# Twelve-block decoder on one core: layer norm statistics taken by the block ahead, one root per norm

### What is the reference?

```python
def _layernorm(x, axis=-1, eps=1e-05):
    m = jnp.mean(x, axis=axis, keepdims=True)
    v = jnp.var(x, axis=axis, keepdims=True)
    return (x - m) / jnp.sqrt(v + eps)

x = x + _L0_attn_ref(_layernorm(x), ...)
x = x + _L0_xattn_ref(..., _layernorm(x), ctx_2048)
x = x + _L0_ffn_ref(_layernorm(x), ...)
...
x = x + _L3_ffn_ref(_layernorm(x), ...)
```

### Which lines change?

A new helper, `row_stats`, is called by DVE right behind the residual additions of ten stages: the three that use `attention`, the two `bit_ffn`, `l1_xattn`, `l2_attn`, `l2_ffn`, `l3_attn` (in its last round over the heads) and `l3_xattn`. It takes `bn_stats` of the tiles just added and `bn_aggr` of those of the call before. The norm behind such a stage aggregates what the last call left, takes one Ln and one Exp for all 16 tiles, one product for the mean, and shares each chunk two tiles to two between DVE and ACT (`DT` = 2). `l0_xattn` has no such call, and the norm behind it, like the first of the program, is as before. ACT's table of Ln and Exp is no longer loaded at the head of each norm and stage where it is still there; `bit_ffn` and `l2_ffn`, which use another, load it at their end.

```diff
+def row_stats(g, dve, tiles):
+
+    dve.drain()
+    for t in g.known[-1] if g.known else []:
+        dve.bn_aggr(g.mv[:, t, :], g.st[:, t, :])
+    for t in tiles:
+        dve.bn_stats(g.st[:, t, :], g.X[:, t, :])
+    g.known.append(list(tiles))
...
 def layer_norm(nc, g, tag, step=1, turned=True, early=None):
...
+    known, g.known = g.known, []
...
+        DT = 2 if known else 1
...
+                def factors():
+                    for t in known[-1]:
+                        dve.bn_aggr(mv[:, t, :], st[:, t, :])
+                    dve.drain().then_inc(stats_ready, NCH)
+                    dve.wait_ge(rstd_ready, n0 + NCH)
+                    dve.scalar_tensor_tensor(nm[:, :], mv[:, :, 0], -1.0, rs[:, :], ALU.mult, ALU.mult)
+                    dve.drain().then_inc(nm_ready, NCH)
...
+                    for t in range(t0, t0 + DT):
+                        last = dve.tensor_scalar(g.XN[:, t, :], g.X[:, t, :], mv[:, t, 0:1], rs[:, t:t + 1], ALU.subtract, ALU.mult)
+                    last.then_inc(xd_ready, 1)
...
-                act.preload_act_table_set("natural_log_exp_and_others")
+                if not known:
+                    act.preload_act_table_set("natural_log_exp_and_others")
...
-                    for t in range(i * TPC + 1, (i + 1) * TPC):
+                    for t in range(i * TPC + DT, (i + 1) * TPC):
...
+                if known:
+                    act.wait_ge(stats_ready, n0 + NCH)
+                    act.activation(rs[:, :], mv[:, :, 1], ACT.Ln, bias=g.eps[:, 0:1])
+                    act.drain()
+                    act.activation(rs[:, :], rs[:, :], ACT.Exp, scale=-0.5).then_inc(rstd_ready, NCH)
+                    normal(0)
+                    normal(1)
+                    normal(2)
...
# attention
                     dve.tensor_tensor(flat(g.X[:, i:i + 1, :]), flat(g.X[:, i:i + 1, :]), pm[:, 0:D], ALU.add).then_inc(pm_free, 1)
+                    row_stats(g, dve, [i])
...
# bit_ffn
                     dve.scalar_tensor_tensor(x, py[:, :], ys[:, t:t + 1], x, ALU.mult, ALU.add).then_inc(y_added, 1)
+                    row_stats(g, dve, [t])
...
# l2_attn
                         dve.tensor_tensor(xv, xv, out.rearrange("p (k d) -> p k d", d=D), ALU.add).then_inc(free, 1)
+                        row_stats(g, dve, [x0, x0 + 1])
...
# l3_attn
+                        if o // NCH == NKH - 1:
+                            row_stats(g, dve, range(o % NCH * TPC, (o % NCH + 1) * TPC))
```

More of the change, by code:

```diff
@@ L94, in _ @@
             pool.memset(g.eps[:, :], LN_EPS)
+def row_stats(g, dve, tiles):
[5 more added lines that the diff above has]
+    g.known.append(list(tiles))
 def layer_norm(nc, g, tag, step=1, turned=True, early=None):
     awaited, g.awaited = g.awaited, None
+    known, g.known = g.known, []
+    assert not known or sorted(sum(known, [])) == list(range(NT))
     with ExitStack() as ctx:
@@ L103, in layer_norm @@
         g.norms, g.turns = g.norms + 1, g.turns + (1 if turned else 0)
+        DT = 2 if known else 1
         used, g.used = g.used, []
-        st = s.sb("st", [P, NT, 6])
-        mv = s.sb("mv", [P, NT, 2])
+        st, mv = g.st, g.mv
         rs = s.sb("rs", [P, NT])
@@ L131, in stats @@
                     last.then_inc(stats_ready, 1)
-                def normal(i):
[L134 to L138, removed]
+                def factors():
[5 more added lines that the diff above has]
+                    dve.drain().then_inc(nm_ready, NCH)
+                def normal(i):
+                    tiles, t0 = slice(i * TPC, (i + 1) * TPC), i * TPC
+                    if not known:
+                        dve.wait_ge(rstd_ready, n0 + i + 1)
+                        dve.scalar_tensor_tensor(nm[:, tiles], mv[:, tiles, 0], -1.0, rs[:, tiles], ALU.mult, ALU.mult).then_inc(nm_ready, 1)
+                    for t in range(t0, t0 + DT):
+                        last = dve.tensor_scalar(g.XN[:, t, :], g.X[:, t, :], mv[:, t, 0:1], rs[:, t:t + 1], ALU.subtract, ALU.mult)
+                    last.then_inc(xd_ready, 1)
                 def copy(i):
@@ L143, in copy @@
                         dve.tensor_copy(g.XT[:, 1, i * CH:(i + 1) * CH], pt[:, i, 1, :])
[L145 to L151, removed]
+                if known:
+                    factors()
+                    normal(0)
+                    normal(1)
+                    normal(2)
+                else:
+                    stats(0)
+                    stats(1)
+                    normal(0)
+                    stats(2)
+                    normal(1)
+                    stats(3)
+                    normal(2)
                 copy(0)
@@ L177, in copy @@
                         act.activation(g.XT[:, 0, i * CH:(i + 1) * CH], pt[:, i, 0, :], ACT.Copy)
[L179 to L185, removed]
+                if known:
+                    act.wait_ge(stats_ready, n0 + NCH)
+                    act.activation(rs[:, :], mv[:, :, 1], ACT.Ln, bias=g.eps[:, 0:1])
+                    act.drain()
+                    act.activation(rs[:, :], rs[:, :], ACT.Exp, scale=-0.5).then_inc(rstd_ready, NCH)
+                    normal(0)
+                    normal(1)
+                    normal(2)
+                else:
+                    rstd(0)
+                    rstd(1)
+                    normal(0)
+                    rstd(2)
+                    normal(1)
+                    rstd(3)
+                    normal(2)
                 copy(0)
@@ L1343, in add @@
                     dve.tensor_tensor(g.X[:, t:t + 2, :], g.X[:, t:t + 2, :], py[:, :, :], ALU.add).then_inc(y_added, 1)
+                    row_stats(g, dve, [t, t + 1])
                 for n in range(NCH + 1):
@@ L1959, in _ @@
                         last.then_inc(done, 1)
+                        row_stats(g, dve, range((2 * h + i) * TPC, (2 * h + i + 1) * TPC))
 def l3_attn(nc, g, a):
@@ L2752, in added @@
                     dve.tensor_tensor(group(g.X, i), group(g.X, i), group(g.XN, i), ALU.add)
+                    row_stats(g, dve, range(i * TPC, (i + 1) * TPC))
                 states(0)
@@ L2992, in build_program @@
         g = Core()
-        g.used, g.norms, g.turns = [], 0, 0
+        g.used, g.norms, g.turns, g.known = [], 0, 0, []
         s = Scope(nc, g, ctx, "core")
@@ L2998, in build_program @@
         g.CT = s.sb("CT", [P, DC, TOK])
+        g.st = s.sb("st", [P, NT, 6])
+        g.mv = s.sb("mv", [P, NT, 2])
         g.ident = s.sb("ident", [P, P])
```

### What does the profiler show before the change?

The page is one execution under the profiler, slowest core; times in us unless marked ns, Lnnn a source line. Parts: engine busy times, 40 slices in busy tenths (PEclk is TensorE's granted clock), DMA queues, the critical chain, the costliest instruction groups (busy, mean ns, idle before and its releaser), DMA issues. The chain is left out here.

```text
span 4815.0 us, 142985 instructions
## 1 busy us (share of the span) xinstructions
PE 4134.3 (86%) x62044; PEld 2706.1 (56%) x62052; DVE 3237.9 (67%) x6019; ACT 2128.8 (44%) x3774; POOL 1514.5 (31%) x1605
## 2 busy tenths in 40 slices
PE   8527886677777887997999999999999999779999
PEld 6415654323325664443677777777777777445555
DVE  7897734788897787744677777777777777531111
ACT  3545533654444554322555555555555555221111
POOL 1001200198893220000344433443334433212222
PEclk9868987889889998998999999999999999789999
DMA  1000000133341001001000000000001000031111
GB/s 34 19 27 11 2 12 20 59 119 122 118 141 42 2 2 33 20 0 40 12 24 21 21 21 24 22 21 21 21 22 26 21 17 4 8 125 54 50 53 44
DMA packets 72967, 175.11 MB, mean 36 GB/s; under 512 B 14578, under 2 KB 27892, under 8 KB 69748
## 3 DMA queue, kind: packets, MB, share of 16 engines
q1 hardware_dynamic: 72340, 165.96, 11.1%
HBM read 163.04 MB, written 2.88 MB: 34 GB/s over the span
## 5 line engine op out<-in xcount | busy, mean ns | idle before, releaser
L1684 POOL TENSOR_TENSOR ssm_ub<-ssm_dtu,ssm_bcn 128x512 f32<-128x512 f32 x256 | 324.5, 1294 | 305.0 <-DMA ssm_bcn<-ssm_bct 302.6
L2437 POOL TENSOR_TENSOR dn_eb<-dn_ee,dn_cc 128x512 f32<-128x512 f32 x64 | 66.7, 1042 | 1043.4 <-DVE dn_cc L2551 1043.4
L2977 DVE TENSOR_TENSOR moe_hh<-moe_si,moe_pu 128x512 f32<-128x512 f32 x104 | 71.4, 687 | 450.6 <-PE moe_pu L2866 444.3
L2481 DVE SCALAR_TENSOR_TENSOR core_XN<-dn_bA,dn_w,core_XN 128x504 f32<-128x504 f32 (+2 forms) x384 | 280.6, 731 | 44.0 <-ACT core_XN L2318 24.0
L1583 ACT ACTIVATE ssm_da<-core_XN,ssm_al 128x504 f32<-128x504 f32 x240 | 163.2, 683 | 254.0 <-DVE ssm_ph L1751 169.4
L2144 PE MATMUL dn_bA<-core_XT,dn_w 128*128 128x512 f32 x512 | 259.3, 630 | 18.7 <-DVE core_XN L2481 13.4
L2910 ACT ACTIVATE moe_si<-moe_pg 128x512 f32<-128x512 f32 x104 | 62.1, 597 | 467.1 <-PE moe_pg L2866 467.1
L2929 POOL TENSOR_TENSOR moe_hw<-moe_hh,moe_cb 128x512 f32<-128x512 f32 x100 | 126.4, 1264 | 451.3 <-DVE moe_hh L2977 393.2
L1570 PE MATMUL ssm_py<-ssm_hc,core_ident 128*128 128x512 f32 x352 | 201.0, 674 | 65.0 <-DVE ssm_hc L1755 34.9
L2276 PE MATMUL dn_po<-dn_wo,dn_cT 128*128 128x256 f32 x1024 | 242.3, 390 | 3.3 <-issue 2.2
L1751 DVE TENSOR_TENSOR_SCAN ssm_ph<-ssm_da,ssm_ub 128x512 f32<-128x512 f32 x168 | 205.0, 1220 | 30.0 <-POOL ssm_ub L1684 17.1
(11 more groups left out here) (521 smaller groups left out, 10450.2 us busy)
## 6 DMA issues: line engine op xcount, KB each, us to landing
ssm_bcn<-ssm_bct SPq DMA_DIRECT2D x128, 512.0 KB, 3.7
dn_cb<-dn_cum SPq DMA_DIRECT2D x32, 512.0 KB, 4.8
dn_w<-in_dn_w SPq DMA_DIRECT2D x32, 388.0 KB, 3.3
moe_cb<-moe_rows SPq DMA_DIRECT2D x64, 192.0 KB, 2.8
moe_w<-in_moe_w SPq DMA_DIRECT2D x26, 384.0 KB, 9.8
moe_cb<-moe_rows SPq DMA_DIRECT2D x64, 128.0 KB, 3.0
dn_wo<-in_dn_w SPq DMA_DIRECT2D x16, 256.0 KB, 5.1
moe_cb<-moe_rows SPq DMA_DIRECT2D x64, 64.0 KB, 2.6
```

The costliest lines, as they stand in the source:

```text
L1684: pool.tensor_tensor(ub[u % NUB][:, :], dtu[q % 2][:, c, :], bcn[i % NB][:, 0, :], ALU.mult).then_inc(ub_ready, 1)
L2481: last = dve.scalar_tensor_tensor(dst[:, :, n:S], src[:, :, 0:S - n], w[i // NCH % 2][:, at:at + 1], dst[:, :, n:S], ALU.mult, ALU.add)
```

### How long did it take before?

| what | value |
|---|---|
| time, median of 3 | 4816.47 us |
| time of the profiled execution | 4816.8 us |
| its span | 4815.0 us |
| PE busy | 4134.3 us (86%) |
| DVE busy | 3237.9 us (67%) |
| ACT busy | 2128.8 us (44%) |
| POOL busy | 1514.5 us (31%) |
| mean granted TensorE clock | 0.936 |

### What was predicted before the run?

With nothing overlapping between stages, each norm's whole length was taken to be on the path. Norm savings less statistics costs, 46 - 9 - 18 - 8 - 5 = 6 us saved, gave 4810 us, 8 times in 10 between 4790 and 4829.

### Did it help?

The edit hardly moved the run time (-0.3%).

The changed kernel takes 4805.52 us (median of 10 runs, 4800.26 to 4822.23), the kernel before 4822.2 us in the same comparison (median of 10). One run of the kernel before took 11938.01 us, and one of the experiment with the norm in its old order 13468.83 us; the ratios leave out such slow runs. The ratio is 0.997 with a 95% interval of 0.9959 to 0.998, so 0.3% faster, about 14 us. The prediction was 4810 us, within 4790 to 4829, from a kernel before of 4816.47 us.

The account below looks back on a forecast made before the run.

Parts of the forecast that it names:

- A norm's whole length is on the path, since nothing overlaps between stages: Between two stages: nothing overlaps, so a norm's whole length, 14.7 us for one with transposes, is on the path.
- 4.2 us for each norm with transposes, 6 for one without, 46 in all: Ten changed norms: 4.2 us saved in each of eight with transposes, 6 us in each of two without; 46 us.
- Statistics left at a stage's end, 9 us: Stage ends, all exposed: 0.5 us in three attentions, 1.0 in two stages of pairs, 1.9 in three of fours; 9 us.
- The quantised feed-forwards pay 0.55 us a tile in both, 18 us: Both quantised feed-forwards: DVE never waits, so 16 tiles add 0.55 us each in both stages; 18 us.
- 8 us for the attentions, 5 for the scan stage: Inside stages: DVE has room in three attentions, charged 8 us; the scan stage, DVE and POOL nearly full, 5 us.
- the strong counter-case: Attention chains carry every statistic, 16 x 0.55 us in each of three stages: 26 us in place of 8, giving 4828 us.
- The table loads give nothing: ACT's table loads lay beside DVE's and PE's work, so dropping them gives nothing.

### Why was the prediction right, and which steps of it missed?

The cause of the measured 0.3%: with the statistics at hand the blocks behind ten norms start 43 us sooner in all, and having them at hand costs 34 us, 9.5 of them at the stages' ends and the rest inside the stages. With the statistics taken behind the additions but every norm left as it was, the kernel was 34 us slower than before (4852.59 against 4818.28 us, ratio 1.007, 1.0057 to 1.0082). From that kernel to the changed one the time between a stage's last addition and the next block's start falls from 188.3 to 145.1 us in all; by the ratios the two kernels are 48 us apart. No part pays without the others: with the statistics moved and the norm in its old order the ratio was 0.9993 (0.9981 to 1.0005), with the new order but the statistics taken at the head of the norm 1.0017 (1.0008 to 1.0027), and with both but ACT's table loads back 0.9991 (0.9982 to 1.0001).

The forecast was 6 us saved, from 46 us in the norms less 40 for the statistics, and 14 were measured. That 4810 us came within 5 us of the measured 4805.5 is in part luck, as the kernel before was 6 us slower in this comparison than in the runs that the forecast started from; and the range of 4790 to 4829 us took in no change at all and a loss. Step by step:

- **A norm's whole length is on the path, since nothing overlaps between stages.** This step failed at three of ten norms. The next block's loads are issued by SyncE during the norm, and they run beside it. Ahead of the last block those are 26 weight loads at 0.67 us each, 17.4 us, and all engines wait for the last issue; there the work from the last addition to the norm's end became 2.35 us shorter and the block started 1.6 us later, since the statistics of the last four tiles delay the first issue. With 22 of them issued in the block itself the time from the last addition to the block's start fell from 21.0 to 12.2 us; the ratio was 0.9961, for 0.997, in intervals that overlap. Two more blocks, the cross blocks of levels 2 and 3, now wait for their loads to land (the last one was issued 0.1 us before the norm's end, and the first product came 3.2 us after it); there the gains over the kernel before were 1.8 and 1.4 us. The Trainium skill, "Perfetto Trace Analysis", section "Optimizing DMA Performance", names the issuing engine's sequencer as a bound of its own, visible as a track solid with DMA slices that are not data movement; SyncE's single row of 26 issues in 17.4 us ahead of the last block is that picture.
- **4.2 us for each norm with transposes, 6 for one without, 46 in all.** The sum came out near (43 us, against the kernel with the statistics taken twice, so that those at the stages' ends are left out), by two errors that cancel. The six that nothing held up gave 4.1 to 6.1 us, 5.1 in the mean. Their transposes start some 3.5 us sooner, as forecast, and then take 5.49 to 6.65 us and not 4 x 1.94 = 7.8: PE no longer waits for ACT between the chunks, and the granted clock rose on the way (0.50 in the first 1.2 us, 0.71 in the mean of the other 4.4, in the norm behind the second attention). In five of the six the kernel before took 7.3 to 7.4 us for them, with the last two chunks at the higher clock in the norm behind the first attention; the one that the forecast was read from, at 8.2 us with the clock at 0.50 and then 0.57, was the slowest. The one without transposes and without late loads gave 6.2 us. The three held up gave 0, 3.1 and 3.6 us.
- **Statistics left at a stage's end, 9 us.** Right: 9.5 us.
- **The quantised feed-forwards pay 0.55 us a tile in both, 18 us.** Mis-sized: the bodies grew by 4.5 and 7.3 us, and fell by 4.0 and 7.2 us when the statistics were left out of them alone. In the second a tile takes 0.50 us more, as DVE never waits there. In the first, with 1024 hidden features, the additions were mostly 4.27 to 4.45 us apart and are now mostly 4.65 to 4.86, because part of the 0.5 us went into DVE's waits for ACT (2.6 us in eight waits before, 0.4 after). The two pay 11.3 us and the norms behind give 8.8. Without the statistics in them the kernel took 4800.52 us, ratio 0.9953 (0.9935 to 0.9971), an interval that overlaps with the changed kernel's.
- **8 us for the attentions, 5 for the scan stage.** The body of the scan stage, the mixer of level 2, is 576.3 and 580.5 us in the two traces without statistics and 583.8 to 588.0 us in six with them, 7.0 us by the means. The three attentions together grew by 3.3 us in the same way. DVE's waits there take most of the statistics up, so the strong counter-case, 26 us in these stages, did not come about. By the traces the scan stage pays worse than the quantised ones: the block behind it starts only 1.8 us sooner, since it waits for its loads. The attention block of level 3, which the sum put at its end alone, grew by 3.5 us too, for 1.4 us behind it. Leaving the statistics out there was not tried.
- **The table loads give nothing.** True against the kernel before, where the load of 1.28 us ran beside longer statistics. But in the new norm Ln is due 0.24 us after the aggregation begins, and with the loads back Ln started 1.02 us later, the ten norms were 8.5 us longer together and the ratio was 0.9991. So this term was worth 10 us by the ratios and not nothing, not as a gain over the old norm but as the condition of the new one's. The Trainium skill, "ScalarE: Activation LUTs", section "What ACT_TABLE_LOAD costs", has 1283 ns for the load, which the trace shows, and a drain of 1380 ns for a switch to a different set. Here the set was already the one loaded, and Ln began as the load ended, with no drain to be seen.

What stays open: the steps of the traces add up to 34 us saved between the stages less about 26 in them (7.0 scan, 3.3 attentions, 11.8 feed-forwards, 3.5 in the attention block of level 3), 8 us, where the runs give 14 (10 to 20). A block whose code is the same differs between traces by up to 8 us: with the statistics in it the cross block of level 1 took 161.1 to 165.6 us, and that of level 3 65 to 66 us in four traces and 58.6 to 58.7 in two. In the trace of the changed kernel PE was granted 1.2 GHz for some 10 us of the latter, where one of the two short ones had 2.4 GHz. So the rest can't be assigned to a stage.

### What carries over to other kernels?

Work taken out of a serial section is worth its length only where that section isn't waiting for something else at its end; look at every engine that takes part in the meeting, the one that issues loads too. Moving work behind an earlier stage's operations costs little where their engine waits, and its full length, drain included, where that engine is the bound: place it stage by stage, and set each stage's price against what the norm behind it gives. A change that clears the head of a section uncovers what used to run beside it, such as a table load, and must take that away as well.

### What did the runs show of the hardware?

- bn_stats of a 128x256 float32 tile takes DVE 0.33 us back to back (16 in 5.32 us) and bn_aggr 0.07 (16 in 1.17); with a drain ahead of them they start 0.09 us behind the addition.
- A table load of ACT takes 1.28 us also where the set is already loaded.
- SyncE needs 0.67 us to issue a load of 384 KB over 128 partitions (26 in 17.41 us), and begins a small one 0.34 to 0.49 us after the one before.
- 32 transposes without a break took 5.49 us, and the granted clock rose from 0.50 to a mean of 0.71 on the way. With a pause ahead of each chunk of eight it stayed at 0.50 to 0.57 in one norm, 1.94 us a chunk, and rose to 0.92 by the third chunk in another, which took 1.17 us.
- In a stretch of 10 us of the cross block of level 3 with PE busy throughout, the granted clock was 0.50 in the trace of the changed kernel and 1.00 in one of a kernel with the same code up to there (17 products against 33).
